# Rows quantised ahead inside attention: a shorter chain, six sequences instead of five, mask and row sums moved between engines

## The chip, the cores and the metric

One core of a Trainium2 chip runs one program. The metric is the device time of one execution in microseconds (us). Three timed runs of the kernel before gave 280.08, 280.44 and 281.56, so its median is 280.44. The engines are named as in the profile: PE (TensorE, matrix products and transposes), DVE (VectorE), ACT (ScalarE), POOL (GpSimd, which can't read PSUM) and SP (which here only starts transfers).

## The reference

Eight sequences of 512 rows of 128 numbers go through a "macaron" block: half a feed-forward part, attention, half a feed-forward part. All of it is fp32.

```python
x = x + 0.5 * ffn(layernorm(x))      # first part
x = x + attention(layernorm(x))      # causal, one head of 128
x = x + 0.5 * ffn(layernorm(x))      # second part

def attention(x):
    scores = (x @ W_q) @ (x @ W_k).T / sqrt(128)      # per sequence, 512 x 512
    scores = where(above the diagonal, -inf, scores)
    return softmax(scores) @ (x @ W_v)

def ffn(x):          # 128 -> 352 -> 128
    gate, y = fp4(x) @ fp4(w_gate).T, fp4(x) @ fp4(w_up).T
    return fp4(silu(gate) * y) @ fp4(w_down).T
# fp4: per block of 16 numbers a scale max|x|/6, then rounding to the grid 0, .5, 1, 1.5, 2, 3, 4, 6
```

## The kernel before

All rows stay in SBUF in one tile, `resid`. Every engine has its own hand-written stream of instructions, and semaphores tie the streams together. The streams are built by `run_layers`, which lists steps of the first feed-forward part, of attention and of the second feed-forward part. A step has parts 0 to 3, and `b` or `k` is the number of the sequence in it.

**Attention.** In step k, part i works on row tile i (128 rows) of sequence k. PE makes the scores of tile i+1 (L1299), adds the causal mask to the last 128 columns with a bf16 product `ident_b` x `causal` (L1300), turns the probabilities of tile i-1 into PSUM (L1314) and multiplies the turned ones of tile i-2 with the values (L1325, into `b_g`). DVE takes the negated row maximum (`nmax`, L1090), ACT takes the exponent and with the same instruction the row sum (L786). The two banks of scores are free again when ACT's exponent has read them. The turned probabilities are copied out of PSUM by ACT for tiles 1 and 2 (L774) and by DVE for tiles 0 and 3 (L1064). One step later DVE inverts the sums (L1110) and adds the four mixed tiles to `resid` (L1072). Beside this each step prepares a later sequence: POOL normalises sequence k+2 (L438 to L453), PE turns sequence k+1 (L1359), multiplies it by the joined query and key weight (L1363) and by the value weight (L1369), and ACT copies these out (`anT`, `aqT`, `av`).

**Rows ahead.** The second feed-forward part needs each sequence's rows normalised and quantised (`late_xq`). For the first `AHEAD` = 5 sequences this is done inside attention, for the other three in steps 0 to 5 of the second feed-forward part. The chain of one sequence m spans several attention steps, counted from its own step m:

- step m+1, part 3: DVE statistics (L880). Step m+2: part 0, DVE mean and variance (L886), POOL inverse deviation (L438 to L445); parts 1 and 2, ACT `xn` (L620), two tiles each
- step m+3: part 1, DVE `x_amax`, `x_down_scale`, `x_inv` (L891 to L904); part 3, POOL `x_v` (L459)
- step m+4: part 0, ACT `x_nscale`, `x_sq`, `x_magic` (L629 to L652); part 1, POOL `x_sum` (L467); part 2, DVE `x_ngrid` (L938); part 3, POOL `late_xq` (L472)

**Second feed-forward part.** A step handles two pairs of row tiles. PE makes gate (L1209) and up (L1219), ACT the silu (`sg`, L664), DVE the product `hid` (L911), `h_amax`, `h_down_scale`, `h_inv`, POOL `h_v` (L479), ACT its square (L674), DVE `h_sum` (L954) and `h_ngrid` (L962), POOL `hq` (L498), then PE turns it (L1233) and makes the down product (L1258). The quantising of sequences 5 to 7 stands between these. In its first step DVE reads the statistics of sequence 5 (L880, L886), in its second it quantises that sequence (L891 to L904, L938).

## Time and profile before

| | before |
|---|---|
| median of 3 runs | 280.44 us |
| profiled execution, its own time | 279.99 us |
| its span, first to last instruction | 278.1 us |
| outside the span | 1.89 us |
| busy PE, DVE, ACT, POOL | 241.2, 223.0, 180.6, 202.7 us |
| mean granted TensorE clock | 0.982 of full |

The first feed-forward part ends, and attention begins, between about 83 and 120 us. Attention runs alone from 120 to about 187 us, and the second feed-forward part from there to the end. Busy time of PE is modelled, so 100% there says that its queue was never empty, and not that it was at its peak.

### The profile page before, as it was taken

The numbers are of one execution on the slowest core, as the hardware profiler recorded it, in microseconds if no ns is written. First come the engines' busy times: TensorE is split into PE (matmuls) and PEld (weight loads), VectorE is DVE, ScalarE is ACT, GpSimd is POOL, SyncE is SP. The second block draws the span as 40 slices with busy tenths as digits, with TensorE's granted clock in tenths as the row PEclk, the third lists the DMA queues.
The fourth block names the chain that finished last, engine by engine and source line by source line (L and its number), as shares of the span: only waits on it lengthen the run. The fifth ranks groups of instructions, "written<-read, shape, count | busy, mean of one in ns | idle before, by whom it ended". The sixth has DMA issues, their size and how long they took to land.

```text
span 278.1 us, 5248 instructions
## 1 busy us (share of the span) xinstructions
PE 241.2 (87%) x1451; PEld 183.9 (66%) x1451; DVE 223.0 (80%) x569; ACT 180.6 (65%) x414; POOL 202.7 (73%) x275
## 2 busy tenths in 40 slices
PE   0591969999999999999999999978789899999995
PEld 0460557777777769877787676854367567667684
DVE  3887899999999967527777897568999898987884
ACT  2564476777777564765577977874649658757562
POOL 3667497977979997444658699536788998996682
PEclk9997799999999999999999999999799999999999
DMA  7700000000000000000000000000000110110104
GB/s 186 222 0 1 0 2 2 0 1 0 0 0 2 1 0 2 0 0 4 1 2 1 1 2 0 2 1 1 0 2 0 39 40 0 40 38 2 38 0 116
DMA packets 7423, 5.23 MB, mean 19 GB/s; under 512 B 294, under 2 KB 6630, under 8 KB 7398
## 3 DMA queue, kind: packets, MB, share of 16 engines
q1 hardware_dynamic: 6459, 4.38, 5.6%
q10 hardware_dynamic: 939, 0.56, 0.7%
q8 instruction: 11, 0.18, 0.3%
q14 instruction: 14, 0.11, 0.1%
HBM read 2.83 MB, written 2.10 MB: 18 GB/s over the span
## 4 chain that ended last, share of the span: by engine, by line
PE 37%; POOL 18%; issue 17%; DVE 17%; ACT 8%; DMA 1%; DVEq 0%; ACTq 0%; POOLq 0%
PE b_d L1258 8%; PE b_g L1209 6%; PE b_s L1299 4%; PE b_u L1219 3%; PE b_g L1325 3%; POOL xq L472 3%; DVE hid L911 3%; POOL hq L498 2%; ACT xn L620 2%; DVE ffn_norm_stats L880 2%; PE b_g L1233 2%; DVE h_ngrid L962 2%; PE b_d L1254 2%; PE b_x L1192 2%; POOL late_xq L472 2%
## 5 line engine op out<-in xcount | busy, mean ns | idle before, releaser
L1209 PE MATMUL b_g<-wguT,xqT 128*128 128x352 f32 x128 | 46.5, 485 | 6.9 <-ACT hqT L688 4.3
L1258 PE MATMUL b_d<-wdT,hqT 128*128 128x128 f32 x372 | 50.5, 277 | 0.8 <-ACT hqT L688 0.7
L498 POOL TENSOR_TENSOR hq<-h_ngrid,h_nscale 128x352 f32<-128x352 f32 x63 | 48.3, 787 | 2.7 <-DVE h_ngrid L962 2.2
L479 POOL TENSOR_TENSOR h_v<-hid,h_inv 128x704 f32<-128x704 f32 x31 | 43.1, 1389 | 9.3 <-DVE h_inv L933 8.9
L1258 PEld LDWEIGHTS b_d<-wdT,hqT 128*128 128x128 f32 x372 | 45.8, 191 | 3.7 <-ACT hqT L688 0.8
L1219 PE MATMUL b_u<-wguT,xqT 128*128 128x352 f32 x128 | 44.4, 470 | 1.9 <-DVE hid L911 1.9
L688 ACT ACTIVATE hqT<-b_g 128x384 f32<-128x384 f32 x64 | 27.8, 487 | 12.9 <-PE b_g L1233 12.9
L1209 PEld LDWEIGHTS b_g<-wguT,xqT 128*128 128x128 f32 x128 | 22.6, 195 | 19.2 <-ACT hqT L688 7.2
L911 DVE TENSOR_TENSOR hid<-sg,b_u 128x704 f32<-128x704 f32 x32 | 27.7, 866 | 7.5 <-PE b_u L1219 6.3
L1219 PEld LDWEIGHTS b_u<-wguT,xqT 128*128 128x128 f32 x128 | 23.5, 194 | 15.3 <-DVE hid L911 4.5
L620 ACT ACTIVATE xn<-resid,ffn_norm_nmean_rstd,ffn_norm_rstd 128x128 f32<-128x128 f32 (+1 forms) x64 | 26.8, 484 | 8.5 <-POOL ffn_norm_nmean_rstd L445 8.5
L664 ACT ACTIVATE sg<-b_g 128x704 f32<-128x704 f32 x32 | 24.1, 753 | 11.0 <-PE b_g L1209 10.8
L1233 PEld LDWEIGHTS b_g<-ident,hq 128*128 128x128 f32 x192 | 22.1, 141 | 11.2 <-ACT sg L664 4.6
L954 DVE SCALAR_TENSOR_TENSOR h_sum<-b_s,h_v 128x704 f32<-128x704 f32 x31 | 26.7, 860 | 3.5 <-ACT b_s L674 3.5
L1233 PE MATMUL b_g<-ident,hq 128*128 128x128 f32 x192 | 26.9, 274 | 2.3 <-ACT sg L664 1.7
L915 DVE TENSOR_REDUCE h_amax<-hid 128x44 f32<-128x704 f32 x32 | 28.2, 882 | 0.8
L962 DVE SCALAR_TENSOR_TENSOR h_ngrid<-b_s,h_sum 128x704 f32<-128x704 f32 x31 | 27.4, 883 | 0.3
L674 ACT ACTIVATE b_s<-h_v 128x704 f32<-128x704 f32 x31 | 23.7, 763 | 5.9 <-DVE h_ngrid L962 4.0
L1299 PE MATMUL b_s<-anT,aqT 128*128 128x128 f32 (+3 forms) x64 | 23.2, 449 | 1.8 <-ACT probs L786 1.8
L1090 DVE TENSOR_REDUCE nmax<-b_s 128x1 f32<-128x128 f32 (+3 forms) x32 | 15.3, 477 | 10.8 <-PE b_s L1300 7.5
L1325 PE MATMUL b_g<-av,probsT 128*128 128x128 f32 x160 | 23.2, 276 | 0.1
L459 POOL TENSOR_TENSOR x_v<-xn,x_inv 128x512 f32<-128x512 f32 x16 | 17.5, 1092 | 7.0 <-DVE x_inv L904 6.9
(123 smaller groups left out, 473.8 us busy)
## 6 DMA issues: line engine op xcount, KB each, us to landing
out<-resid SPq DMA_DIRECT2D x7, 256.0 KB, 2.7
resid<-L_attn_x SPq DMA_DIRECT2D x2, 256.0 KB, 5.1
w_gate_raw<-L_ffn_w_gate ACTq DMA_DIRECT2D x1, 176.0 KB
w_up_raw<-L_ffn_w_up SPq DMA_DIRECT2D x1, 176.0 KB
w_down_raw<-L_ffn_w_down ACTq DMA_DIRECT2D x1, 176.0 KB, 5.3
out<-resid SPq DMA_DIRECT2D x1, 128.0 KB, 2.3
out<-resid SPq DMA_DIRECT2D x2, 64.0 KB, 1.6
qkv_raw<-L_attn_W_q ACTq DMA_DIRECT2D x1, 64.0 KB, 4.4
```

The source lines that it names most:

```text
L479: g.tensor_tensor(h_v4[:, j, :].rearrange("p (n k) -> p n k", k=BLOCK), hid[:, j, :, :].rearrange("p t (n k) -> p (t n) k", k=BLOCK), h_in ...
L498: g.tensor_tensor(hq[:, j, t, 0:F].rearrange("p (n k) -> p n k", k=BLOCK), h_ngrid[:, j, t * F:(t + 1) * F].rearrange("p (n k) -> p n k", ...
L620: last = s.activation(xn[:, par, t, :], resid[:, bass.ds(b * T + t, 1), :], ACT.Identity, bias=ffn_norm.nmean_rstd[:, t:t + 1], scale=ffn_ ...
L911: v.tensor_tensor(hid[:, j, :, :], sg[:, j, :, :], b_u[:, :, 0:F], ALU.mult).then_inc(s_h, 1)
L915: v.tensor_reduce(h_amax[:, j, :, 0:4], hid[:, j, :, :].rearrange("p t f -> p (t f)").rearrange("p (a c k) -> p a c k", c=4, k=BLOCK), AX. ...
L962: v.scalar_tensor_tensor(halves(h_ngrid, j), b_s[:, :, 0:F], ROUND_BASE, halves(h_sum, j), ALU.add, ALU.subtract).then_inc(s_hgrid, 1)
L1209: last = t_.matmul(b_g[:, t, 0:F], xqT[:, par, c * P:(c + 1) * P], wguT[:, 0, :], start=True, stop=True)
L1219: last = t_.matmul(b_u[:, t, 0:F], xqT[:, par, c * P:(c + 1) * P], wguT[:, 1, :], start=True, stop=True)
L1233: last = t_.transpose(b_g[:, t, c * P:(c + 1) * P], hq[:, j, t, c * P:(c + 1) * P], ident[:, :])
L1258: last = t_.matmul(at, hqT[0:r, t, c * P:(c + 1) * P], wdT[0:r, c, :], start=not start and not before_last and c == 0, stop=(c == FC - 1))
L1299: t_.matmul(b_s[:, i % 2, 0:w], aqT[:, par, i * P:(i + 1) * P], anT[:, par, 0:w], start=True, stop=False)
L1325: last = t_.matmul(b_g[:, par, i * P:(i + 1) * P], probsT[:, i % 2, c * P:(c + 1) * P], av[:, par, c, :], start=(c == 0), stop=(c == i))
```

## The change

It touches three things.

**Mask and sums.** The masking product on PE goes away. The joined weight is negated, so the scores come out negated. DVE then adds a tile `above` (0, or 3e38 above the diagonal) to them, writes the result to a new SBUF tile `masked`, and takes the minimum over the row in the same instruction. The compiler makes two instructions of it: the pass, and a second one that writes the minimum out. ACT reads `masked` instead of PSUM and no longer sums. The sum comes from PE: the values get a 129th column of ones, so a mixed tile is 129 columns wide; the fourth tile goes to bank `b_d`. Two reciprocals (of three sums and of one) stand in front of the additions. PE's next scores wait for DVE's minimum instead of ACT's exponent.

**Chain.** The rows ahead take one step less: statistics, mean and variance and the inverse deviation are all in step m+1, part 3; `xn` in parts 0 and 1 of step m+2; `x_amax` to `x_inv` and `x_v` in part 3 of the same step; the rest in step m+3 (`x_ngrid` in part 3).

**Six sequences.** `AHEAD` is 6. Sequence 5 is quantised in attention. Sequences 6 and 7 keep the steps 2 and 3, 4 and 5 of the second feed-forward part.

```diff
-    AHEAD = 5
+    AHEAD = 6
@@ second part: which rows a step scales (and, alike, normalises)
-            m = AHEAD + (k - 1) // 2
-            return (m, m % 2) if k >= 1 and k % 2 == 1 and m < B else None
+            m = AHEAD + (k - 3) // 2
+            return (m, m % 2) if k >= 3 and k % 2 == 1 and m < B else None
@@ POOL, att_step
-                if ahead(k - 2) and 0 in parts:
-                    inv_std(ffn_norm, B + b - 2, False)
-                if ahead(k - 4) and 1 in parts:
-                    x_add_magic(B + b - 4)
+                if ahead(k - 3) and 1 in parts:
+                    x_add_magic(B + b - 3)
...
+                if ahead(k - 2) and 3 in parts:
+                    pool.wait_ge(s_xsum, B + b - 2)
+                    x_quotient(B + b - 2, (k - 2) % 2)
                 if ahead(k - 3) and 3 in parts:
-                    pool.wait_ge(s_xsum, B + b - 3)
-                    x_quotient(B + b - 3, (k - 3) % 2)
-                if ahead(k - 4) and 3 in parts:
-                    x_rescale(B + b - 4, late_xq[:, bass.ds((b - 4) * T, T), :])
+                    x_rescale(B + b - 3, late_xq[:, bass.ds((b - 3) * T, T), :])
+                if ahead(k - 1) and 3 in parts:
+                    inv_std(ffn_norm, B + b - 1, False)
@@ ACT, att_step
-                        if i == 0 and k >= 2:
-                            act.wait_ge(s_rinv, b - 1)
-                        s.activation(probs[:, i % 2, 0:w], b_s[:, i % 2, 0:w], ACT.Exp, bias=nmax[:, i:i + 1],
-                                     accum_out=rowsum[:, k % 2, i:i + 1]).then_inc(s_exp, 1)
+                        s.activation(probs[:, i % 2, 0:w], masked[:, i % 2, 0:w], ACT.Exp, bias=nmax[:, i:i + 1],
+                                     scale=-1.0).then_inc(s_exp, 1)
+                    if i in (2, 3) and seq(k):
+                        probs_copy(n - 1, i - 1, k == 0 and i == 2)
...
-                    if i == 0 and ahead(k - 4):
-                        x_scales(B + b - 4)
-                        x_square(B + b - 4)
-                        x_round_number(B + b - 4, b - 3)
-                    if i == 1 and ahead(k - 2):
+                    if i == 0 and ahead(k - 3):
+                        x_scales(B + b - 3)
+                        x_square(B + b - 3)
+                        x_round_number(B + b - 3, b - 2)
+                    if i == 0 and ahead(k - 2):
                         act.wait_ge(s_xv, B + b - 3)
                         x_normalise(B + b - 2, b - 2, k % 2, (0, 1))
-                    if i == 2 and ahead(k - 2):
+                    if i == 1 and ahead(k - 2):
                         x_normalise(B + b - 2, b - 2, k % 2, (2, 3))
@@ DVE, add_mixed and att_step
+                v.reciprocal(rinv[:, par, 0:T - 1],
+                             b_g[:, par, 0:(T - 1) * MR].rearrange("p (t c) -> p t c", c=MR)[:, :, D])
+                v.reciprocal(rinv[:, par, T - 1:T], b_d[:, par * MR + D:(par + 1) * MR]).then_inc(s_rinv, 1)
                 dve.wait_ge(s_rinv, b + 1)
...
-                        if k > 0:
-                            dve.wait_ge(s_exp, n - 3)
-                        v.tensor_reduce(nmax[:, i:i + 1], b_s[:, i % 2, 0:(i + 1) * P], AX.X, ALU.max,
-                                        negate=True).then_inc(s_nmax, 1)
+                        if k > 0 or i >= 2:
+                            dve.wait_ge(s_exp, n - 1)
+                        v.tensor_tensor_reduce(masked[:, i % 2, 0:(i + 1) * P], b_s[:, i % 2, 0:(i + 1) * P],
+                                               above[:, (T - 1 - i) * P:], 1.0, 3.0e38, ALU.add, ALU.min,
+                                               nmax[:, i:i + 1]).then_inc(s_nmax, 1)
...
+                    if i == 3 and ahead(k - 2):
+                        x_largest(B + b - 2, (k - 2) % 2)
+                        x_down(B + b - 2)
+                        x_inverse(B + b - 2)
+                    if i == 3 and ahead(k - 3):
+                        x_take_magic(B + b - 3)
                     if i == 3 and ahead(k - 1):
                         moments(ffn_norm, B + b - 1, b - 1, True)
+                        dve.wait_ge(ffn_norm.s_stats, B + b)
+                        mean_variance(ffn_norm)
@@ PE, scores
                 if not first:
-                    pe.wait_ge(s_exp, n - 1)
-                t_.matmul(b_s[:, i % 2, 0:w], aqT[:, par, i * P:(i + 1) * P], anT[:, par, 0:w], start=True, stop=False)
-                t_.matmul(b_s[:, i % 2, i * P:w], ident_b[:, :], causal[:, :], start=False,
+                    pe.wait_ge(s_nmax, n - 1)
+                t_.matmul(b_s[:, i % 2, 0:w], aqT[:, par, i * P:(i + 1) * P], anT[:, par, 0:w], start=True,
                           stop=True).then_inc(s_sc, 1)
```

On DVE, in a whole attention step (part 1 to the next step's part 0), before. `x_amax` to `x_inv` are the quantising of the rows ahead, `nmax` is the row maximum:

```order
L1110 RECIPROCAL rinv<-rowsum 128x4
L891 TENSOR_REDUCE x_amax<-xn 128x32
L898 TENSOR_SCALAR x_down_scale<-x_amax 128x11x3
L904 RECIPROCAL x_inv<-x_down_scale 128x33
L1090 TENSOR_REDUCE nmax<-b_s 128x1
L1072 SCALAR_TENSOR_TENSOR resid<-b_g,rinv,resid 128x128 x4
L938 TENSOR_TENSOR x_ngrid<-x_magic,x_sum 128x512
L1090 TENSOR_REDUCE nmax<-b_s 128x1
L880 BN_STATS ffn_norm_stats<-resid 128x6 x4
L1090 TENSOR_REDUCE nmax<-b_s 128x1
L886 BN_AGGR ffn_norm_mean_var<-ffn_norm_stats 128x2 x4
```

The same stretch of DVE in the changed kernel, where `masked,nmax` is the masking pass and the `ISA nmax` behind it writes the minimum out:

```order
L1073 RECIPROCAL rinv<-b_g 128x3
L1075 RECIPROCAL rinv<-b_d 128x1
L1079 SCALAR_TENSOR_TENSOR resid<-b_g,rinv,resid 128x128 x3
L1079 SCALAR_TENSOR_TENSOR resid<-b_d,rinv,resid 128x128
L1097 ISA masked,nmax<-b_s,above 128x512
L1097 ISA nmax 128x1
L893 TENSOR_REDUCE x_amax<-xn 128x32
L900 TENSOR_SCALAR x_down_scale<-x_amax 128x11x3
L906 RECIPROCAL x_inv<-x_down_scale 128x33
L940 TENSOR_TENSOR x_ngrid<-x_magic,x_sum 128x512
L882 BN_STATS ffn_norm_stats<-resid 128x6 x4
L888 BN_AGGR ffn_norm_mean_var<-ffn_norm_stats 128x2 x4
```

The quantising of the rows ahead has moved from in front of the two wide maxima to behind the last of them.

On ACT, from the copy of the turned rows (`anT`) to the widest exponent of a whole attention step, before:

```order
L795 ACTIVATE anT<-b_x 128x512
L629 ACTIVATE x_nscale<-x_down_scale 128x33
L641 ACTIVATE x_sq<-x_v 128x512
L652 ACTIVATE x_magic<-x_sq,round_base 128x512
L786 ACTIVATE probs,rowsum<-b_s,nmax 128x256
L798 ACTIVATE aqT<-b_x 128x512
L620 ACTIVATE xn<-resid,ffn_norm_nmean_rstd,ffn_norm_rstd 128x128 x2
L786 ACTIVATE probs,rowsum<-b_s,nmax 128x384
L774 ACTIVATE probsT<-b_u 128x256
L620 ACTIVATE xn<-resid,ffn_norm_nmean_rstd,ffn_norm_rstd 128x128 x2
L786 ACTIVATE probs,rowsum<-b_s,nmax 128x512
```

And ACT in the changed kernel:

```order
L799 ACTIVATE anT<-b_x 128x512
L633 ACTIVATE x_nscale<-x_down_scale 128x33
L645 ACTIVATE x_sq<-x_v 128x512
L656 ACTIVATE x_magic<-x_sq,round_base 128x512
L624 ACTIVATE xn<-resid,ffn_norm_nmean_rstd,ffn_norm_rstd 128x128 x2
L788 ACTIVATE probs<-masked,nmax 128x256
L802 ACTIVATE aqT<-b_x 128x512
L624 ACTIVATE xn<-resid,ffn_norm_nmean_rstd,ffn_norm_rstd 128x128 x2
L788 ACTIVATE probs<-masked,nmax 128x384
L778 ACTIVATE probsT<-b_u 128x256
L788 ACTIVATE probs<-masked,nmax 128x512
```

Both pairs of `xn` have moved one exponent earlier.

On DVE, from the last addition of attention into the second feed-forward part, before:

```order
L1072 SCALAR_TENSOR_TENSOR resid<-b_g,rinv,resid 128x128 x4
L938 TENSOR_TENSOR x_ngrid<-x_magic,x_sum 128x512
L880 BN_STATS ffn_norm_stats<-resid 128x6 x4
L886 BN_AGGR ffn_norm_mean_var<-ffn_norm_stats 128x2 x4
L911 TENSOR_TENSOR hid<-sg,b_u 128x704
L915 TENSOR_REDUCE h_amax<-hid 128x11x4
L925 TENSOR_SCALAR h_down_scale<-h_amax 128x44
L933 RECIPROCAL h_inv<-h_down_scale 128x44
L911 TENSOR_TENSOR hid<-sg,b_u 128x704
L891 TENSOR_REDUCE x_amax<-xn 128x32
L898 TENSOR_SCALAR x_down_scale<-x_amax 128x11x3
L915 TENSOR_REDUCE h_amax<-hid 128x11x4
```

And in the changed kernel:

```order
L1079 SCALAR_TENSOR_TENSOR resid<-b_d,rinv,resid 128x128
L940 TENSOR_TENSOR x_ngrid<-x_magic,x_sum 128x512
L913 TENSOR_TENSOR hid<-sg,b_u 128x704
L917 TENSOR_REDUCE h_amax<-hid 128x11x4
L927 TENSOR_SCALAR h_down_scale<-h_amax 128x44
L935 RECIPROCAL h_inv<-h_down_scale 128x44
L913 TENSOR_TENSOR hid<-sg,b_u 128x704
L917 TENSOR_REDUCE h_amax<-hid 128x11x4
```

Everything of sequence 5's rows has left this stretch; the `x_ngrid` that stays is now that of sequence 5 instead of 4.

## Rows read from the trace of the kernel before

**Rows 1.** Stretches: length; busy PE, weight load, DVE, ACT, POOL; PE clock; DMA.

```profile
121.00:141.00 20.00, 20.00 (x140) 15.83 (x139) 13.35 (x57) 13.01 (x38) 12.33 (x22) 1.00 0.01 2
...
161.00:181.00 20.00, 19.22 (x129) 14.43 (x128) 14.55 (x52) 16.81 (x46) 15.99 (x23) 1.00 0.00 1
181.00:201.00 20.00, 15.68 (x66) 9.64 (x64) 15.89 (x39) 13.32 (x27) 11.28 (x13) 0.94 0.00 1
```

**Rows 2.** Order of time on PE: start us, duration; the query product of four steps.

```profile
129.09 1.02 PE L1363 MATMUL b_x<-anT,w_qk 128*128 128x512 f32 x2
...
137.07 1.02 PE L1363 MATMUL b_x<-anT,w_qk 128*128 128x512 f32 x2
...
145.66 1.02 PE L1363 MATMUL b_x<-anT,w_qk 128*128 128x512 f32 x2
...
154.25 1.02 PE L1363 MATMUL b_x<-anT,w_qk 128*128 128x512 f32 x2
```

**Rows 3.** Order of time on POOL: `x_sum` of attention steps 4 to 6, `x_v` of step 5.

```profile
154.80 1.27 POOL L467 TENSOR_TENSOR x_sum<-x_magic,x_v 128x512 f32<-128x512 f32 x1 [2.39 <-ACT x_magic L652]
...
163.70 1.27 POOL L467 TENSOR_TENSOR x_sum<-x_magic,x_v 128x512 f32<-128x512 f32 x1
...
168.86 1.06 POOL L459 TENSOR_TENSOR x_v<-xn,x_inv 128x512 f32<-128x512 f32 x1
...
172.61 1.27 POOL L467 TENSOR_TENSOR x_sum<-x_magic,x_v 128x512 f32<-128x512 f32 x1
```

**Rows 4.** Busy us by stretch, one whole attention step.

```profile
154.25:163.15 8.90, 8.72 (x59) 6.52 (x58) 7.86 (x32) 7.36 (x21) 7.98 (x12) 1.00 0.01 3
```

**Rows 5.** Chain that ended last, steps 6 to 8: start us, us, what.

```profile
176.56 0.06 PE b_s L1300
...
180.09 0.58 DVE x_amax L891
...
182.72 0.61 DVE x_ngrid L938
```

**Rows 6.** Groups by form, 110 to 190 us: count, busy us, mean ns of one.

```profile
L1090 DVE TENSOR_REDUCE nmax<-b_s 128x1 f32<-128x512 f32 x8 | 5.5, 688 | 2.2 <-PE b_s L1300 2.2
...
L954 DVE SCALAR_TENSOR_TENSOR h_sum<-b_s,h_v 128x704 f32<-128x704 f32 x2 | 1.7, 860 | 1.0 <-ACT b_s L674 1.0
```

**Rows 7.** The same view on ACT.

```profile
L786 ACT ACTIVATION_READ_ACCUMULATOR probs<-b_s,nmax 128x1 f32 x32 | 6.4, 201 | 0.0
```

**Rows 8.** Order of time on ACT and DVE, end of attention.

```profile
173.37 0.87 ACT L620 ACTIVATE xn<-resid,ffn_norm_nmean_rstd,ffn_norm_rstd 128x128 f32<-128x128 f32 x2
...
186.09 0.17 DVE L1110 RECIPROCAL rinv<-rowsum 128x4 f32<-128x4 f32 x1
...
187.42 1.12 DVE L1072 SCALAR_TENSOR_TENSOR resid<-b_g,rinv,resid 128x128 f32<-128x128 f32 x4 [1.17 <-PE b_g L1325]
```

**Rows 9.** Order of time on DVE, start of the second feed-forward part.

```profile
190.01 0.87 DVE L880 BATCH_NORM_STATS2 ffn_norm_stats<-resid 128x6 f32<-128x128 f32 x4
...
191.21 0.85 DVE L911 TENSOR_TENSOR hid<-sg,b_u 128x704 f32<-128x704 f32 x1
...
194.82 0.69 DVE L891 TENSOR_REDUCE x_amax<-xn 128x32 f32<-128x512 f32 x1 [0.25 <-ACT xn L620]
...
198.90 0.88 DVE L911 TENSOR_TENSOR hid<-sg,b_u 128x704 f32<-128x704 f32 x1
...
201.51 1.29 DVE L938 TENSOR_TENSOR x_ngrid<-x_magic,x_sum 128x512 f32<-128x512 f32 x1
...
203.86 0.82 DVE L911 TENSOR_TENSOR hid<-sg,b_u 128x704 f32<-128x704 f32 x1
```

**Rows 10.** Order of time on PE, second feed-forward part.

```profile
189.30 1.35 PE L1219 MATMUL b_u<-wguT,xqT 128*128 128x352 f32 x4
...
197.94 2.28 PE L1209 MATMUL b_g<-wguT,xqT 128*128 128x352 f32 x4 [1.87 <-ACT sg L664]
```

**Rows 11.** One us of that stretch, columns as in Rows 1.

```profile
199.00:200.00 1.00, 1.00 (x3) 0.34 (x2) 0.97 (x2) 1.00 (x2) 0.85 (x2) 0.50 0.00 0
```

More of the change, by code:

```diff
@@ L1078, in att_step @@
                     n = 4 * b + i
-                    if i == 0 and ahead(k - 2):
-                        dve.wait_ge(ffn_norm.s_stats, B + b - 1)
                     if i == 3 and ahead(k - 1):
@@ L1323, in mix @@
                         pe.wait_ge(s_att, b - 1)
+                if i == T - 1 and first_last:
+                    pe.wait_ge(s_ffn, B)
                 for c in range(i + 1):
-                    last = t_.matmul(b_g[:, par, i * P:(i + 1) * P], probsT[:, i % 2, c * P:(c + 1) * P],
+                    last = t_.matmul(mixed_rows(par, i), probsT[:, i % 2, c * P:(c + 1) * P],
                                      av[:, par, c, :], start=(c == 0), stop=(c == i))
```

65 lines of the change are left out of this document (27 added, 38 removed).

## The prediction

> **What bounds the kernel now.** Read first the busy time by stretch [rows 1]. The first feed-forward part and its constants are the same program before and after, so attention (about 120 to 187 us) and the start of the second feed-forward part decide. From 121 to 141 us PE's queue is never empty: PE sets the pace. From 161 to 181 us PE is at 19.2 of 20 and POOL at 16.0, and from 181 to 201 us nobody is full (PE 15.7, DVE 15.9): there a chain of waits is the limit.
>
> Then the order of time. The query product of PE comes once per attention step [rows 2]: 7.98 us apart between steps 1 and 2, 8.59 apart after that. `x_sum` on POOL starts every 8.90 and 8.91 us in steps 4 to 6 [rows 3]. In such a step POOL makes all five of its jobs (the inverse deviation twice, `x_sum`, two passes for `an`, `x_v`, `late_xq`) one behind the other, and the second and third `x_sum` start with no idle time in front. So attention has two limits: PE where few rows ahead are made, POOL's row of jobs where all are. Last read the chain at the end of attention [rows 5] and DVE's order at the start of the second feed-forward part [rows 9].
>
> **PE loses the mask.** The 32 masking products are listed at 0.06 us each in the chain [rows 5], four a step, so 0.24. The mixed tiles get 129 columns for 128, which gives back under 1% of the mixing products, 0.02. A PE-bound step goes from 7.98 to about 7.76. The step after 137.07 took 8.59 because ACT makes `xn` in front of an exponent that PE's next scores wait for; now they wait only for DVE's minimum. I take 7.76 there too. From step 0 to step 3 that is 0.22 + 0.22 + 0.83 = 1.3, so step 3's query product comes at 145.66 - 1.3 = 144.4.
>
> **POOL's full steps.** `x_sum` came 154.80 - 154.25 = 0.55 behind the query product when it was first made [rows 2, 3]. It is now first made in step 3, at 144.4 + 0.55 = 144.9. The jobs and their order on POOL are the same ring as before (`x_v`, `late_xq`, inverse deviation, `x_sum`, inverse deviation, `an`), only one step earlier in k, so full steps stay 8.90. There are now three of them instead of two: 144.9 + 26.7 = 171.6 for `x_sum` in step 6, against 172.61. **Attention to step 6: -1.0.** Most of what PE wins is eaten here.
>
> **DVE.** It is busy 7.86 of 8.90 us in a full step [rows 4], and it gets more. The masking pass reads PSUM and SBUF and writes as many columns as it reads. No row shows it. From below: the maximum it replaces, 0.69 at 512 columns [rows 6]. From above: twice that, what an SBUF pass took when a second operand stood against POOL (1.29 for 512 columns [rows 9]). The nearest row is `h_sum`, also one operand from PSUM and one from SBUF: 0.86 for 704 columns, which at the same fixed part gives about 0.68 for 512. I take 0.03 more per pass than the maximum. The second instruction that writes the minimum out is bounded by 0 and by ACT's 0.20 for its read of the sum [rows 7]; I take 0.10. With a second reciprocal (0.17 [rows 8]) and the wait between them and the additions, a full step has 7.86 + 0.12 + 0.40 + 0.17 + 0.1 = 8.65, under POOL's 8.90 by 0.25. The cover is thin: each 0.1 more per pass costs 0.4 a step, of which all but 0.25 shows. The Trainium skill (VectorE: DVE Perf Modes, Two Vector instructions with no wait between them) also has an operation with an accumulator output as two instructions, but gives no price; the sum stays as it is.
>
> **New waits.** DVE's minimum of tile 3 now waits for the exponent of tile 1 (the `masked` buffer). On ACT that exponent stands behind `x_magic` and the first `xn` pair (0.87 [rows 8]). Behind the waiting minimum are queued `x_amax` to `x_inv`, which POOL's `x_v` waits for. In a full step POOL gets to `x_v` 5.16 behind `x_sum` (163.70 and 168.86 [rows 3]); one inverse deviation and `an` stand between. By then ACT has done two pairs of `xn`, an exponent and a copy, some 2.5, and DVE its 1.2 of quantising: 3.7. Hidden. In steps 6 and 7 there is no `an`, and it is not.
>
> **End of attention.** In the chain before, `x_amax` to `x_inv` (180.09 to 181.03, about 1.2 with its issue) and `x_ngrid` (0.61) stand in front of the last wide maximum [rows 5]. Both are now behind it: -1.8. Against that, in step 7 ACT's `xn` waits for sequence 5's inverse deviation, which POOL makes only behind `late_xq`, and the exponents of tiles 1 and 2 queue behind it: +0.5. The two reciprocals now come behind the last mixed tile, in front of the last addition: 2 x 0.17 and one wait, +0.4. **End of attention: -0.9.** Removing ACT's 32 reads of the sum (0.20 each, about half of it seen by the next instruction) is paid for by an exponent that reads SBUF; I count both as nothing.
>
> **Start of the second part.** Before the first `hid` DVE did sequence 5's statistics (190.01 to 191.21 [rows 9]). `hid` could have started when the up product was there, at 189.30 + 1.35 = 190.65 [rows 10]: -0.5. Between the first pair's `hid` (191.21) and the third (198.90) DVE did `x_amax`, `x_down_scale` and `x_inv` (0.69 and two short ones, about 1.2) and waited for ACT's `xn` with it: -1.1. Between 198.90 and 203.86 it did `x_ngrid` at 1.29, drawn out from its usual 0.6: -1.1. **Start: -2.7.** POOL and ACT lose their share of the same rows. From there the ring DVE, POOL, ACT goes on with the same program, and I see nothing that would take the lead back, since steps 2 to 7 are limited by that ring and not by a store.
>
> **Sum.** -1.0 - 0.9 - 2.7 = -4.6. The profiled execution took 279.99, so 275.4; its span would be 273.5 and 1.89 lie around it. The median before is 0.45 above that execution. I say 275.7.
>
> **The rivals.**
>
> *The masking pass is dear (8%).* DVE takes the end position. The price: 1280 columns a sequence at about one more ns per column is 1.3 us, if the pass runs at half rate. A full step then has 8.65 + 1.3 = 9.95 on DVE against 8.90, and steps 3 to 7 each lose about 1.05, and steps 1 and 2 some 0.3 since the row maximum now gates PE's scores; the last two minima are late by 0.8. That is 5.3 + 0.6 + 0.8 = 6.7 on top of 275.4: 282, slower. It decides from a pass about 0.3 us dearer than the maximum on average. For it: `x_ngrid` at 1.29. Against it: `h_sum`, with one operand in PSUM, stays at 0.86 beside a busy POOL. The Trainium skill (Vector Engine (DVE) Microarchitecture Reference, Points that are easy to get wrong) says that such an operation halves its throughput with two SBUF sources that aren't bf16; here one source is in PSUM, so by its letter the rule spares this pass.
>
> *PE's clock falls in attention (12%).* Before 197.94 PE had idled 1.87 us, and then four gate products took 2.28 us [rows 10] at a granted clock of 0.50, the 1.2 GHz level [rows 11]. In the full steps PE has now 7.76 of work in 8.90, over 1 us idle each, in one place (before the turned probabilities of tile 1). Once at the lower level attention's products double for a few us: +1.8, as there. 277.5. Against it: from 161 to 181 us, with 0.8 of 20 idle, the clock stays at 1.00 [rows 1]. The skill (TensorE: Matmul & The Clock Gate, What's actually happening) ties the lower level to how busy PE was; that would also let the drop near 198 vanish, which the sum doesn't need.
>
> *The lead of the second part is given back (14%).* PE or POOL there is nearly full, so the ring closes up again within two steps. Then only attention's 1.9 stays: 278.1.
>
> *It wins more (6%).* If DVE, relieved in part 1, lets PE close its remaining gaps, the end of attention wins another 1.5 and the clock drop near 198 goes: 273.0.
>
> **How the numbers follow.** My forecast has 60%, between 273.8 and 277.4. Half a percent of the median, 1.4 us, is what can be told from no change. Faster than 279.04: 60 + 12 + 6 and nearly all of the 14, less a tail of the forecast: 0.87. Slower than 281.84: 0.06, most of the dear pass. The rest, 0.07, is the same. The range goes from 273.0 to 279.2: it takes in the clock and the lead given back, and leaves out the dear pass.
>
> **What would show it.** Masking passes of about 0.7 us at 512 columns, with a short second instruction; query products 7.8 apart up to step 3; three gaps of 8.9 between four `x_sum`, the fourth about 1 us earlier than 172.61; the last addition of attention ending near 186.7 instead of 188.54; the fourth `hid` of the second part near 199.3. The forecast is wrong if DVE has no idle time in the full steps, if `x_sum` comes more than 9.1 apart, or if the lead at the fourth `hid` is not there at the end.

## The result, and the profile after

The changed kernel takes 278.77 us (median of 6 runs, 278.24 to 278.92) against 280.64 for the kernel before (6 runs, 280.08 to 281.56): ratio 0.9919, 95% interval 0.9899 to 0.9938. Measured again in a second comparison it gave 0.9889 (0.9869 to 0.9908). So it is faster by 0.8 to 1.1%, 1.9 to 3.1 us, where 4.7 us were forecast. The profiled execution took 278.24, its span is 276.5.

The span alone (278.1 and 276.5) hides part of what happened, because the two profiled executions did not enter attention at the same time. Below, times are counted from R, the last `hid` of the first feed-forward part (107.43 before, 108.03 after). Everything up to R is the same program but for some constants. One execution of each kernel was traced; that their marks can be compared is seen in the first `x_sum` of attention, which comes 37.10 or 37.11 from R in all eleven traces that have the change's mask and chain.

| from R, us | before | changed | changed again |
|---|---|---|---|
| R itself | 107.43 | 108.03 | 108.17 |
| `x_sum` of step 6 | 65.18 | 64.77 | 64.76 |
| end of attention's last addition | 81.11 | 81.36 | 81.35 |
| fourth `hid` of the second part | 96.43 | 93.94 | 93.93 |
| last `hid` | 156.56 | 154.31 | 154.31 |

Two executions of one kernel agree to 0.01 us in every row but the first. From R on, the change wins 2.25 us, and all of it at the start of the second part; attention itself wins 0.4 up to step 6 and has lost 0.25 by its end.

The stretches of [rows 1] (length; busy PE, weight load, DVE, ACT, POOL; PE clock; DMA), after:

```profile
121.00:141.00 20.00, 20.00 (x133) 15.92 (x132) 14.38 (x70) 13.96 (x30) 12.26 (x22) 1.00 0.01 2
...
161.00:181.00 20.00, 17.96 (x116) 13.76 (x114) 16.15 (x71) 15.69 (x36) 16.25 (x26) 1.00 0.01 2
181.00:201.00 20.00, 16.18 (x73) 9.99 (x72) 15.49 (x34) 12.47 (x25) 10.09 (x9) 1.00 0.00 0
```

PE still fills the first stretch. In the second it does less (17.96 for 19.22) although all comes earlier: somebody else sets the pace. The clock is 1.00 in all three; the 0.94 of before is gone.

The query products that answer to [rows 2], order of time on PE:

```profile
144.52 1.02 PE L1366 MATMUL b_x<-anT,w_qk 128*128 128x512 f32 x2
...
152.94 1.02 PE L1366 MATMUL b_x<-anT,w_qk 128*128 128x512 f32 x2
...
162.17 1.02 PE L1366 MATMUL b_x<-anT,w_qk 128*128 128x512 f32 x2
```

The four up to 144.52 stand 7.68 apart (7.98 and 8.59 before). After it come 8.42 and 9.23. POOL in that full step, to be held against [rows 3], where `x_sum` came every 8.90:

```profile
154.36 1.27 POOL L471 TENSOR_TENSOR x_sum<-x_magic,x_v 128x512 f32<-128x512 f32 x1
...
157.38 1.04 POOL L454 TENSOR_TENSOR an_scaled<-resid,att_norm_rstd 128x512 f32<-128x512 f32 x1
158.50 1.37 POOL L457 TENSOR_TENSOR an<-an_scaled,att_norm_nmean_rstd 128x512 f32<-128x512 f32 x1
159.83 1.06 POOL L463 TENSOR_TENSOR x_v<-xn,x_inv 128x512 f32<-128x512 f32 x1
...
163.58 1.27 POOL L471 TENSOR_TENSOR x_sum<-x_magic,x_v 128x512 f32<-128x512 f32 x1
```

and the DVE pass that ran beside `an`:

```profile
158.18 0.79 DVE L940 TENSOR_TENSOR x_ngrid<-x_magic,x_sum 128x512 f32<-128x512 f32 x1
```

A full step is now 9.22, and no row of POOL in it shows idle time in front. The whole difference to 8.90 is in one row: `an` takes 1.37 for 1.04. In the kernel before, the same two passes stood like this, POOL first and then DVE:

```profile
156.33 1.02 POOL L441 TENSOR_TENSOR att_norm_rstd<-att_norm_var_eps,minus_half 128x4 f32<-128x4 f32 x1
...
158.95 1.04 POOL L453 TENSOR_TENSOR an<-an_scaled,att_norm_nmean_rstd 128x512 f32<-128x512 f32 x1
```

```profile
156.75 0.68 DVE L938 TENSOR_TENSOR x_ngrid<-x_magic,x_sum 128x512 f32<-128x512 f32 x1
```

There `x_ngrid` lay inside POOL's power of the inverse deviation, and neither was longer.

The masking pass against [rows 6] (groups by form, 110 to 190 us: count, busy, mean ns of one, idle before them):

```profile
L1097 DVE CUSTOM_DVE_ANT_0 masked<-b_s,above 128x512 f32<-128x512 f32 x8 | 5.5, 692 | 4.1 <-ACT probs L788 2.8 <-PE b_s L1301 1.1 <-DVE resid L1079 0.2
...
L1097 DVE DVE_READ_ACCUMULATOR2_ANT nmax<- 128x1 f32 x32 | 2.7, 83 | 0.0
```

It costs 692 ns where the maximum cost 688. Its second instruction lasts 83 ns, and the next one starts with it: at 178.54 both stand side by side in the order of time. The 2.8 us of idle time that end with ACT's `probs` are the new wait for the exponent of tile 1.

The end of attention, ACT in step 7:

```profile
178.66 0.40 ACT L788 ACTIVATE probs<-masked,nmax 128x128 f32<-128x128 f32 x1 [1.05 <-DVE nmax L1097]
179.28 0.23 ACT L633 ACTIVATE x_nscale<-x_down_scale 128x33 f32<-128x33 f32 x1 [0.21 <-POOL late_xq L476]
...
180.90 0.88 ACT L624 ACTIVATE xn<-resid,ffn_norm_nmean_rstd,ffn_norm_rstd 128x128 f32<-128x128 f32 x2
181.69 0.57 ACT L662 ACTIVATE xqT<-b_x 128x512 f32<-128x512 f32 x1
182.17 0.50 ACT L788 ACTIVATE probs<-masked,nmax 128x256 f32<-128x256 f32 x1
```

and DVE behind it, with the four `hid` that answer to [rows 9]:

```profile
179.49 0.09 DVE L1097 DVE_READ_ACCUMULATOR2_ANT nmax<- 128x1 f32 x1
...
182.80 0.69 DVE L1097 CUSTOM_DVE_ANT_0 masked<-b_s,above 128x512 f32<-128x512 f32 x1 [0.59 <-ACT probs L788]
...
188.00 0.18 DVE L1073 RECIPROCAL rinv<-b_g 128x3 f32<-128x3 f32 x1 [1.25 <-PE b_d L1328]
...
188.27 0.87 DVE L1079 SCALAR_TENSOR_TENSOR resid<-b_g,rinv,resid 128x128 f32<-128x128 f32 x3
189.05 0.34 DVE L1079 SCALAR_TENSOR_TENSOR resid<-b_d,rinv,resid 128x128 f32<-128x128 f32 x1
190.22 0.69 DVE L940 TENSOR_TENSOR x_ngrid<-x_magic,x_sum 128x512 f32<-128x512 f32 x1 [0.82 <-POOL x_sum L471]
191.60 0.89 DVE L913 TENSOR_TENSOR hid<-sg,b_u 128x704 f32<-128x704 f32 x1 [0.69 <-PE b_u L1221]
...
198.19 0.88 DVE L913 TENSOR_TENSOR hid<-sg,b_u 128x704 f32<-128x704 f32 x1
...
201.97 0.83 DVE L913 TENSOR_TENSOR hid<-sg,b_u 128x704 f32<-128x704 f32 x1
```

The minimum of tile 1 is ready at 179.58, its exponent starts at 182.17: in between ACT waits 0.21 for `late_xq`, rounds sequence 4, makes the first `xn` pair of sequence 5 (which waits 0.12 for POOL's inverse deviation) and copies `xqT`. All that follows hangs on that exponent, and the last addition ends at 189.39, not at the forecast 186.7; 0.6 of this is R.

### The profile page after: what moved, and what is told of

It reads as the page before. It is cut to its first block, busy times and chain, and to the rows that moved or that the text cites. A ratio compares the mean times of both kernels' runs of the same rounds, so it can differ in the third digit from the quotient of the medians.

```text
span 276.5 us, 5186 instructions
## 1 busy us (share of the span) xinstructions
PE 239.3 (87%) x1419; PEld 183.2 (66%) x1419; DVE 225.6 (82%) x609; ACT 179.0 (65%) x382; POOL 203.1 (73%) x274
## 4 chain that ended last, share of the span: by engine, by line
PE 32%; POOL 22%; DVE 18%; issue 17%; ACT 8%; DMA 1%; POOLq 0%; DVEq 0%; ACTq 0%
PE b_d L1260 8%; PE b_g L1211 6%; DVE hid L913 4%; POOL hq L502 3%; POOL xq L476 3%; PE b_u L1221 3%; POOL ffn_norm_rstd L445 2%; ACT xn L624 2%; PE b_s L1301 2%; POOL late_xq L476 2%; PE b_g L1235 2%; POOL x_v L463 2%; PE b_d L1256 2%; DVE h_ngrid L964 2%; PE b_x L1194 2%
## 5 line engine op out<-in xcount | busy, mean ns | idle before, releaser
L1221 PE MATMUL b_u<-wguT,xqT 128*128 128x352 f32 x128 | 43.7, 464 | 2.0 <-DVE hid L913 2.0
L1097 DVE CUSTOM_DVE_ANT_0 masked<-b_s,above 128x128 f32<-128x128 f32 (+3 forms) x32 | 15.3, 479 | 9.5 <-PE b_s L1301 5.7
L788 ACT ACTIVATE probs<-masked,nmax 128x128 f32<-128x128 f32 (+3 forms) x32 | 17.8, 555 | 7.3 <-DVE nmax L1097 7.1
L1301 PE MATMUL b_s<-anT,aqT 128*128 128x128 f32 (+3 forms) x64 | 21.3, 435 | 0.0
```

The costliest lines, as they stand in the source:

```text
L1221: last = t_.matmul(b_u[:, t, 0:F], xqT[:, par, c * P:(c + 1) * P], wguT[:, 1, :], start=True, stop=True)
L1301: t_.matmul(b_s[:, i % 2, 0:w], aqT[:, par, i * P:(i + 1) * P], anT[:, par, 0:w], start=True, stop=True).then_inc(s_sc, 1)
```

## The experiments

All numbers "from R" are taken as in the table above; where one kernel was traced twice they repeat within 0.02 us, while the medians of runs carry 0.2 to 0.3%. In all these comparisons the kernel before had a median of 281.12 to 281.27.

**1. `x_ngrid` back in part 2.** Experiments 1 to 3 ask where that pass can stand.

```
                     if i == 2 and seq(k - 1):
                         add_mixed(b - 1, (k - 1) % 2, k)
+                    if i == 2 and ahead(k - 3):
+                        x_take_magic(B + b - 3)
...
-                    if i == 3 and ahead(k - 3):
-                        x_take_magic(B + b - 3)
```

> The changed kernel (278.77) with one line back at its old place: VectorE takes `x_ngrid` in part 2 behind the mixed additions, as before the change, and not in part 3 beside GpSimd's second pass for `an`. Theory A (the third part of a step has two passes with two SBUF operands side by side, and each draws the other out): `an` goes back from 1.37 to about 1.04 us, `x_sum` comes every 8.9 us instead of 9.22 in steps 3 to 6, the time falls by three times 0.32 to about 277.8. Rival B (the full step is set by something else, by ACT's order or by the exponent of tile 1 that PE waits for): `x_sum` stays 9.2 apart and the time within 0.3 of 278.8. Rival C (the pass hurts wherever it stands, since GpSimd has no idle time in a full step): `an` is short again but another of GpSimd's passes is drawn out by as much; 278.8 as well, and the table of GpSimd's passes tells B from C.

Measured: 278.85, ratio 0.9918 (0.9896 to 0.994), no better than the change. POOL and then DVE:

```profile
155.35 0.67 POOL L443 TENSOR_TENSOR att_norm_nmean<-att_norm_mean_var,minus_one 128x4 f32<-128x4 f32 x1
...
158.59 1.04 POOL L457 TENSOR_TENSOR an<-an_scaled,att_norm_nmean_rstd 128x512 f32<-128x512 f32 x1
```

```profile
155.27 0.69 DVE L940 TENSOR_TENSOR x_ngrid<-x_magic,x_sum 128x512 f32<-128x512 f32 x1 [1.16 <-POOL x_sum L471]
```

`an` is short again, and a product of four columns now takes 0.67 for its 0.20: the pass starts the moment `x_sum` is done and meets the next thing that POOL reads. The step is 9.37 = 8.90 + 0.47. That is rival C: another POOL instruction is drawn out in place of `an`. Theory A was right about `an` and wrong that part 2 is free.

**2. The same, beside the power.** Part 2, and one wait more:

```
                     if i == 2 and ahead(k - 3):
+                        if seq(k + 2):
+                            dve.wait_ge(att_norm.s_var, 2 * (b + 3))
                         x_take_magic(B + b - 3)
```

> The changed kernel with `x_ngrid` in part 2, where it also waits until GpSimd has begun the power of the inverse deviation (its 1.01 us for four columns, hardly any of it reading memory). In the kernel before, that pass lay inside such a power each time, by chance of the order; moved to part 2 without the wait it met the short product before the power, which took 0.67 for 0.20. Theory A (a VectorE pass with two SBUF operands and a GpSimd pass that reads SBUF hold each other up, whichever they are, and nothing is paid beside the power): `an` 1.04, the short product 0.20, `x_sum` every 8.90 us in steps 3 to 6, step 6's `x_sum` 1.0 earlier against the first part than in the changed kernel, and the end 0.8 to 1.2 earlier: ratio to the kernel before 0.988 to 0.989 for the changed kernel's 0.992. Rival B (the step is set by ScalarE's and TensorE's chain through the exponent of tile 1): `x_sum` stays over 9.1 apart with GpSimd idle in between. Rival C: the steps win 1.0 but the end of attention gives it back.

Measured: 277.31, ratio 0.9873 (0.9853 to 0.9893); the change itself had 0.9889 (0.9869 to 0.9908) in this comparison. `x_sum` on POOL, and the pass on DVE:

```profile
154.11 1.27 POOL L471 TENSOR_TENSOR x_sum<-x_magic,x_v 128x512 f32<-128x512 f32 x1
...
155.63 1.02 POOL L445 TENSOR_TENSOR att_norm_rstd<-att_norm_var_eps,minus_half 128x4 f32<-128x4 f32 x1
...
163.00 1.27 POOL L471 TENSOR_TENSOR x_sum<-x_magic,x_v 128x512 f32<-128x512 f32 x1
```

```profile
155.72 0.69 DVE L940 TENSOR_TENSOR x_ngrid<-x_magic,x_sum 128x512 f32<-128x512 f32 x1 [0.82 <-POOL att_norm_nmean L443]
```

Full steps are 8.89 and 8.90 again, `x_sum` of step 6 comes 63.80 from R for 64.77 (-0.97), and the last `hid` 153.05 for 154.31 (-1.26). 0.97 is three steps of 0.32; the other 0.27 comes from step 6 to step 7 (7.80 for 8.07), where `x_v` takes 1.06 for the 1.31 that it has beside `x_ngrid` in the change. The medians say less than the traces, 0.7 us (277.31 and 278.01 in one comparison), with intervals that overlap; the marks from R are what shows the gain. Theory A holds: a wait added to DVE made the kernel faster, by moving the pass beside the power of four columns.

**3. The pass made twice.**

The first copy goes to a buffer that nobody reads:

```
+                        dve.wait_ge(s_xsum, B + b - 2)
+                        v.tensor_tensor(scratch[:, :], x_magic[:, :], x_sum[:, :], ALU.subtract)
                         x_take_magic(B + b - 3)
```

> The changed kernel with `x_ngrid`'s pass made twice in part 3, the first time into a buffer that nobody reads. VectorE is busy 7.86 of 9.22 us in a full step, so by its own time the extra 0.7 would fit. Theory A (such a pass stops GpSimd while it moves data): the two passes together lie over the end of `an_scaled` and `an` or over `an` and `x_v`, GpSimd's passes there grow by another 0.3 to 0.5 us in sum, `x_sum` comes every 9.5 to 9.7 us in the full steps, and the kernel takes 1.5 to 2.5 us more than the changed one. Rival B (`an` was 1.37 for another reason, its place in the order): `x_sum` stays at 9.22 and the kernel loses under 0.7, from the steps without cover at the end alone.

Measured: 282.33, ratio 1.0049 (1.0025 to 1.0073), 3.6 us above the changed kernel's 278.77 and more than theory A's 2.5; from R the last `hid` comes 3.27 later. POOL and DVE:

```profile
159.66 1.36 POOL L458 TENSOR_TENSOR an<-an_scaled,att_norm_nmean_rstd 128x512 f32<-128x512 f32 x1
160.99 1.50 POOL L464 TENSOR_TENSOR x_v<-xn,x_inv 128x512 f32<-128x512 f32 x1
...
165.35 1.27 POOL L472 TENSOR_TENSOR x_sum<-x_magic,x_v 128x512 f32<-128x512 f32 x1 [0.21 <-ACT x_magic L657]
```

```profile
160.06 1.52 DVE L941 TENSOR_TENSOR x_ngrid<-x_magic,x_sum 128x512 f32<-128x512 f32 x1
```

Each of the two copies costs POOL one wait: `an` 1.36 and `x_v` 1.50 for 1.06. `x_sum` comes every 9.83 to 9.90: 9.22 + 0.44, and 0.2 of idle time for `x_magic`, which is late since `x_v` is. The copy that waits for `an` takes 1.52 for 0.69 on DVE. Rival B is out. The rows fit two engines that exclude each other: the pass at 160.06 can't start before `an` ends at 161.02, runs some 0.56, and `x_v`, issued at 160.99, is 0.44 longer.

The Trainium skill (SBUF — State Buffer, SBUF: two separate sides) says just that: VectorE and GpSimd have one pair of ports in common, held for a whole instruction, and a VectorE operation with two SBUF inputs takes it against a GpSimd operation that reads SBUF. The rows of experiments 1 and 3 agree, and the power of experiment 2 does not: it reads SBUF too, and by the letter `x_ngrid` at 155.72 would wait for its end at 156.65, but took its usual 0.69. There the measurement decides; why the power is spared was not tested. By the same section of the Trainium skill the masking pass, with one input in PSUM, takes no part, and its 692 ns agree as well.

**4. The two halves of the change apart.** The mask on DVE and the sums from PE with the old chain and five sequences:

> The kernel before (280.64) with the mask on VectorE and the row sums from TensorE, the chain of rows ahead, its order and five sequences as before the change. Theory A (the steps that TensorE bounds go to 7.7 us with this part alone, full steps stay at 8.9, the end pays 0.4 for the late reciprocals): query products of steps 1 to 4 come 0.3 + 0.3 + 0.9 + 0.9 earlier in sum, and attention ends about 1.9 earlier; 278.8. If the first part loses the 0.5 us that the changed kernel lost there for a cause in the constants or in code layout, 279.3, and the first `hid` after 31 us is 0.6 late here too. Rival B (the masking pass takes from VectorE what TensorE wins in the full steps): 280.3 or more, with `x_sum` over 9.1 apart.

Measured: 280.36, ratio 0.9966 (0.9949 to 0.9983), a smaller gain than theory A's 278.8. That is rival B's time, but not its mechanism: full steps are 8.92 and 8.91 and not over 9.1, and `x_sum` of step 6 comes 1.21 earlier from R than before (63.97). But the last addition wins only 0.28. PE, end of attention:

```profile
184.95 0.66 PE L1317 MATMUL b_u<-ident,probs 128*128 128x128 f32 x4 [1.63 <-ACT probs L788]
...
186.40 1.78 PE L1330 MATMUL b_d<-av,probsT 128*128 128x129 f32 x8
187.97 1.38 PE L1213 MATMUL b_g<-wguT,xqT 128*128 128x352 f32 x2
```

Behind 1.63 us of idle time the last mixing products take 1.78; in the changed kernel eight such took 1.16. The granted clock of 186 to 190 us is 0.60 here and 1.00 there, so 0.6 is the clock, and 0.3 the reciprocals behind the last mixed tile. The forecast had priced the clock inside the full steps; in this kernel it fell at the end.

The chain, six sequences and ACT's order with the mask still on PE:

> The kernel before with the shorter chain of rows ahead, six sequences for five and ScalarE's order as in the change; the mask stays a product on TensorE and the row sums stay on ScalarE. Theory A (the two parts add up): measured from the last `hid` of the first part to the last one of the second, the changed kernel won 2.25 us and the mask alone 0.40, so this one wins about 1.8; ratio 0.992 to 0.995. Rival B (the parts need each other, since the shorter chain needs the room that the mask leaves on TensorE and ScalarE's row sums hold its exponents): it wins less than 1.0, ratio above 0.996. The distance of `x_sum` in full steps is 9.2 by both, since `x_ngrid` stands beside `an` here too.

Measured: 281.42, ratio 1.002 (1.0004 to 1.0037), slower by hardly more than can be measured. Rival B is right, and more so than it says: from R the last `hid` comes 0.69 later than before, although the start of the second part wins 2.75 here too. The last addition of attention ends 3.45 later (84.56). POOL, PE and DVE in a full step:

```profile
156.39 1.26 POOL L467 TENSOR_TENSOR x_sum<-x_magic,x_v 128x512 f32<-128x512 f32 x1 [0.26 <-ACT x_magic L652]
...
161.53 1.51 POOL L459 TENSOR_TENSOR x_v<-xn,x_inv 128x512 f32<-128x512 f32 x1
```

```profile
158.99 0.69 DVE L1088 TENSOR_REDUCE nmax<-b_s 128x1 f32<-128x512 f32 x1 [1.09 <-PE b_s L1298]
...
160.81 1.31 DVE L938 TENSOR_TENSOR x_ngrid<-x_magic,x_sum 128x512 f32<-128x512 f32 x1
```

A full step is 9.55, where both forecasts had 9.2. The last scores of a sequence wait for the exponent of tile 1, which stands behind the first `xn` pair; DVE's maximum waits 1.09 for them, and `x_ngrid` behind it meets `x_v`. Alone the halves give -0.40 and +0.69 us from R, together -2.25: the two parts need each other. The rows point to the scores that wait for an exponent; the row sums on ACT, which this kernel keeps too, were not tested apart.

**5. Five sequences ahead.** `AHEAD = 5` in the changed kernel, with the second part's rows as before.

> The changed kernel with sequence 5 no longer quantised in attention (AHEAD 5, the rows of the second part as before the change); mask, sums and the shorter chain stay. Theory A (the start of the second part is worth 2.7 us, and sequence 5 costs attention a third full step and a slow step 6): attention wins 9.2 - 7.7 = 1.5 in the third full step and about 1 in step 6 to the end, the second part gives 2.7 back, so about 279.0, no more than 0.5 from the changed kernel. Rival B (the third sequence in attention is nearly free, the late end has other causes): 281.0 or more. Rival C (the lead at the second part's start would be made up anyway): 276.5.

Measured: 279.92, ratio 0.9951 (0.9929 to 0.9972). None of the three prices is hit; theory A comes nearest, but its reason was wrong: the full steps are still three (9.25, 9.23, 9.24), since the shorter chain and not the sixth sequence makes them. The last addition ends 80.19 from R for 81.36: sequence 5 costs 1.17 at the end of attention. From there to the fourth `hid` it is 14.70 for 12.58: it gives 2.12 at the start of the second part. The other 0.62 of the 15.32 before is not sequence 5's, and not the chain's alone either: with only the mask changed the stretch is already 14.92.

**6. Four buffers of `masked`.**

```
-        masked = sb("masked", [P, 2, T * P])
+        masked = sb("masked", [P, 4, T * P])
...
-                        if k > 0 or i >= 2:
-                            dve.wait_ge(s_exp, n - 1)
+                        if k > 0:
+                            dve.wait_ge(s_exp, n - 3)
```

> The changed kernel with four buffers of `masked` for two: the minimum of tile 3 then waits for an exponent of the sequence before, not for that of tile 1. Theory A (the minimum's 1.3 us of waiting in step 6 lies beside ACT's own chain, since `x_amax` behind it waits for ACT's second pair of `xn` anyway): 278.5, between 0 and 0.4 less, the step from `x_sum` of step 6 to that of step 7 at about 7.7 for 8.07. Rival B (this new wait is what made the end of attention late, and it also delays the turned probabilities): about 277.5, and x_sum of step 7 comes 6.6 behind that of step 6, as in the kernel before.

Measured: 278.84, ratio 0.9913 (0.9891 to 0.9936). From R every mark is within 0.02 of the changed kernel's, also the last addition (81.35). Theory A: the new wait that the forecast followed for a paragraph costs nothing.

**7. The exponent of tile 1 first.** ACT, steps 6 and 7:

```
-                    if i == 0 and ahead(k - 3):
+                    if i == (1 if k >= B - 2 else 0) and ahead(k - 3):
...
-                    if i == 0 and ahead(k - 2):
+                    if i == (1 if k >= B - 2 else 0) and ahead(k - 2):
```

> The changed kernel with one order altered in steps 6 and 7: ScalarE takes the exponent of tile 1 (and the copy of the turned queries) before the rounding of rows ahead and the first pair of `xn`. Theory A (the end of attention is late because that exponent, ready at 179.6, stands until 182.2 behind rows ahead): the idle time of TensorE of 0.9 and 1.1 us ahead of tile 1's turned probabilities goes, the exponent of tile 2 comes a little later than now since all four `xn` stand in front of it, and the last addition of attention ends 0.3 to 1.0 earlier. Rival B (what ends attention is ScalarE's total work there, not its order): TensorE's idle time only moves to tile 2, and the last addition stays within 0.2. Rival C: it gets later, because `x_sum` waits for the rounding.

Measured: 278.13, ratio 0.9896 (0.9876 to 0.9917), as the changed kernel beside it (0.9889). PE's idle time moved from tile 1 to tile 2 (1.93 us in step 6 and 1.13 in step 7, in front of its turned probabilities), `x_sum` of step 6 comes 1.74 later and the last addition 0.28 later from R. That is rival B's picture, with some of C: ACT's work there is the limit, and its order says who waits.

**8. The last additions in two pieces.** For the last sequence alone:

```
+                for some, s, at in (((0, 1, 2), 3, ...), ((3,), 4, ...)):
+                    dve.wait_ge(s_o, 4 * b + s)
+                    v.reciprocal(rinv[:, par, some[0]:some[-1] + 1], at).then_inc(s_rinv, 1)
...
+                    last.then_inc(s_att, 1)
```

> The changed kernel with the last sequence's additions in two pieces: the reciprocal and the three additions of tiles 0 to 2 wait only for the mixed tile 2, and the fourth tile's come behind mixed tile 3. Sequence 7's last gate product of the second part waits for the first piece only. Theory A (behind the last mixed tile stand two reciprocals, 0.87 and 0.34 of additions and their waits, 1.6 us from 187.96 to 189.4, of which only a short reciprocal and one addition must): the first `sg` comes 1.0 to 1.4 earlier, the first `hid` 0.7 to 1.4 earlier, and the end 0.7 to 1.4. Rival B (VectorE then waits for `x_ngrid` of sequence 5 in front of the first `hid`, which is not earlier than 190.22): the first `hid` gains 0.7 at most and the third nothing, since the ring DVE, POOL, ACT closes up.

Measured: 278.12, ratio 0.9891 (0.9862 to 0.992). From R the last addition ends 0.85 earlier, the last `hid` 0.78. Theory A holds at its lower end; rival B's first half too, since the first `hid` then stands right behind `x_ngrid`, yet the third keeps the gain.

**9. Experiments 2 and 8 together.**

> Both improvements together: `x_ngrid` in part 2 beside GpSimd's power, and the last additions in two pieces. Theory A (they add): the first gave 1.26 us between the last `hid` of the first part and that of the second, the second gives what it gives alone, so about 2.2 in sum, ratio to the kernel before 0.981 to 0.984. Rival B: with the rows ahead of sequence 5 as late as before, only the first one is left, 0.987.

Measured: 276.50 (275.72 to 277.17), ratio 0.9841 (0.9812 to 0.9871), the best kernel here, ahead of the changed one by 0.5 to 0.8% and at the edge of theory A's 0.981 to 0.984. From R the last `hid` comes 2.16 earlier than in the change (152.15); the two alone gave 1.26 and 0.78. DVE at the seam:

```profile
185.34 0.87 DVE L1078 SCALAR_TENSOR_TENSOR resid<-b_g,rinv,resid 128x128 f32<-128x128 f32 x3
186.40 0.17 DVE L1073 RECIPROCAL rinv<-b_d 128x1 f32<-128x1 f32 x1 [0.19 <-PE b_d L1345]
186.60 0.35 DVE L1078 SCALAR_TENSOR_TENSOR resid<-b_d,rinv,resid 128x128 f32<-128x128 f32 x1
188.48 0.69 DVE L940 TENSOR_TENSOR x_ngrid<-x_magic,x_sum 128x512 f32<-128x512 f32 x1 [1.53 <-POOL x_sum L471]
189.09 0.88 DVE L913 TENSOR_TENSOR hid<-sg,b_u 128x704 f32<-128x704 f32 x1
```

Behind the last mixed tile stand 0.17 and 0.35 where there were 1.4.

**10. Sequence 5's `xn` behind the exponents.**

> The same, and in step 7 ScalarE makes sequence 5's `xn` behind the exponents of tiles 2 and 3 instead of ahead of tile 1's and 2's, with VectorE's scales for it behind the last copy of turned probabilities. With five sequences ahead the end of attention was 1.23 us shorter counted from step 6's `x_sum`: that is sequence 5's price there. Theory A (the price is ScalarE's: two pairs of `xn` in front of the exponents): tile 1's exponent in step 7 comes 0.8 earlier and the last mixed tile ends 0.7 to 1.2 earlier; but `x_v` and `x_sum` of sequence 5 get later and `x_ngrid` meets the first `hid`, so at most half of it is left at the end, ratio 0.3 to 0.5 us below the kernel without it. Rival B: all of it comes back as a wait of the first or second `hid` for `x_ngrid`, the same time within 0.3 or slower.

Measured: 279.54, ratio 0.9937 (0.9918 to 0.9956), 3.0 us slower than without it. Half of theory A is seen: from R, tile 1's exponent starts 1.00 earlier (71.90 for 72.90), the widest one 0.86 and DVE's last copy of turned probabilities 0.88. But the last addition ends at 79.21 for 79.28, because DVE's scales of sequence 5 (76.52 to 77.81) now stand between that copy and the additions. And the start of the second part loses 3.5:

```profile
191.69 0.69 DVE L941 TENSOR_TENSOR x_ngrid<-x_magic,x_sum 128x512 f32<-128x512 f32 x1 [3.79 <-POOL x_sum L471]
192.29 0.88 DVE L914 TENSOR_TENSOR hid<-sg,b_u 128x704 f32<-128x704 f32 x1
```

Rival B, and far beyond its 0.3. Sequence 5's rounding starts on ACT at 80.13 from R for 77.93 and stands in front of the first `sg`, and `x_ngrid` stands in DVE's order ahead of the first `hid`: 2.2 us. The rest is PE's clock: behind 1.48 and 0.77 us of idle time it was granted 0.50 from 194 to 196 us, four up products took 2.67, and the second `hid` waits 1.22 for them. Whether the order would pay with `x_ngrid` moved behind the first pair's `hid` was not tried.

**11. The changed kernel again.**

> The changed kernel once more, nothing altered. Theory A (the 0.5 us that its profiled execution had lost before attention is chance: in each execution the clock of TensorE rises at another point of the weight setup): a ratio to the kernel before between 0.990 and 0.995, and the last `hid` of the first part ahead of the one seen before (108.03) or behind it by up to 0.7 us, while every distance inside attention repeats within 0.1. Rival B (the loss belongs to the changed program, to its constants or its layout): 108.0 again, 0.6 behind the kernel before.

Measured: 278.01, ratio 0.9889, and the marks of the first table. R is 108.17, as late as 108.03, which is what B says of this kernel; but over the fourteen profiled executions of this case R lies between 107.43 (the kernel before) and 108.78, 107.50 for experiment 1 and 108.68 for the chain alone on the old constants. The step is seen on PE near 30 us: four gate products take 2.21 in the kernel before and 2.71 in the changed one (1.35 at full clock), at granted clocks of 0.74 and 0.63 over 28 to 34 us. So most of the 0.6 us is where the clock rises, and it goes with the execution more than with the change; whether the mask's constants shift it by a part was not settled.

## Why the prediction was right and wrong

The direction was right, the size was not: -4.6 were summed, -2.25 are in the trace from R on. The measured 278.8 lies near the 278.1 of the rival in which the second part gives its lead back, but that is chance: of 2.74 only 0.24 was given back, and most of what is missing was lost in attention. (Also, 275.4 and 0.45 make 275.85, where the prediction says 275.7.)

- **PE's steps.** Forecast 7.76, measured 7.68. Right. The first `x_sum` starts at 145.14 for a forecast of 144.9; from R it comes 10.26 earlier than before, for 9.9.
- **"Full steps stay 8.90".** This step failed. They are 9.22, three times. The forecast counted POOL's jobs and their order but not what DVE does beside them: `x_ngrid` had moved from POOL's power to `an`. The sum had -1.0 to step 6; from R it is -0.41, and -1.38 in experiment 2, where that alone is mended. The term was seen in the wrong place: `x_ngrid` at 1.29 [rows 9] was used as an upper bound for the masking pass, and it is the row that shows this collision. Its other side, POOL's pass, wasn't asked for, though the trace of the kernel before has that too. In step 6 `x_v` starts 0.05 behind an `x_ngrid` and takes 1.57 for 1.06:

```profile
173.91 0.69 DVE L938 TENSOR_TENSOR x_ngrid<-x_magic,x_sum 128x512 f32<-128x512 f32 x1
173.96 1.57 POOL L459 TENSOR_TENSOR x_v<-xn,x_inv 128x512 f32<-128x512 f32 x1
```

- **"End of attention -0.9".** The second step that failed, by 1.6. From step 6's `x_sum` to the last addition it is 15.93 before, 16.59 after. The runs split it. Sequence 5 costs 1.23 there (15.36 in experiment 5), where 0.5 was forecast. That 0.5 was the wait for POOL's inverse deviation, which held ACT for 0.12; what it left out are the two pairs of `xn` themselves (0.88 and 0.87), which stand ahead of the exponents of tiles 1 and 2. Experiment 10 shows it from the other side: with the pairs moved these exponents come 1.00 earlier and the widest 0.86. The late reciprocals cost about 0.3 (forecast 0.4). The shorter chain gives 0.87 for the 1.8 forecast: from step 6's `x_sum` to the widest exponent it is 11.43 in the mask alone and 10.56 with five sequences ahead. The 1.8 took DVE's `x_amax` to `x_inv` and `x_ngrid` for the path. Once they were gone DVE's last wide pass did come 1.04 earlier from R than before, but the exponent behind it came at 76.55 for 76.53: ACT's own work was next. The new wait of that pass was suspected and is innocent (experiment 6).
- **The masking pass.** 692 ns for an expected 720, read-out 83 for 100 and hidden. Right, and with it the dear pass is out. DVE has 0.7, 1.2 and 1.3 us idle in the three full steps of 9.22.
- **PE's clock in attention.** It did not fall in the changed kernel; it stayed at 1.00, with 0.1, 1.0 and 1.0 us of idle time in the three full steps.
- **Start of the second part: -2.7.** Measured 15.32 - 12.58 = 2.74. Right, also in its parts (0.46, 1.10 and 1.18 for 0.5, 1.1 and 1.1), though the first has not only the stated cause: experiment 5 keeps the statistics of sequence 5 in front of the first `hid` and wins that 0.46 too, since the `x_ngrid` in front of them is done before. The lower clock near 198 us is gone as well, and that is worth nothing here: the mask alone still has it and experiment 5 has not, and in both the third `hid` comes 7.52 behind the first and the fourth 4.96 or 4.97 behind the third.
- **The lead is kept.** From the fourth to the last `hid` 60.13 before, 60.37 after. 0.24 is given back, all in one step near 248 us, where ACT's `sg` starts 0.2 late with no releaser shown. It is 60.12 in the chain alone and 60.41 in the mask alone, so it goes with the mask's program. Why is open.

Sum from R: -0.41 + 0.66 - 2.74 + 0.24 = -2.25. The rest of what the first comparison showed less (1.87) lies within its interval.

## What to carry to other kernels

When an order moves, list for each moved pass what the other engine is doing at the new place, not only what stands behind it on its own engine. Here a VectorE pass with two SBUF operands was free beside GpSimd's power of four columns and elsewhere drew GpSimd's passes of 512 columns out by 0.25 to 0.5 us, and a wait that held it back paid. Compare traces from a mark behind the start phase: two traces of one kernel then agreed within 0.02 us, where R itself differed by over 1 us between executions that are the same up to there (107.50 and 108.76). And when work is taken off the end of a path, price the next late one before counting the gain, the work itself and not only the wait in front of it.
